# Gather with channels on partitions, spread the similarities by matmuls, and sum transposed squares on VectorE

### Which function is being tuned?

```python
y = einsum('nchw,dc->ndhw', gn(x), Wp) + bp            # 512 channels: 8 heads of 32 "point" and 32 "value"
# each head is split into 2 x 2 regions of 64 x 64 pixels, 64 centres (means of 8 x 8 pixels) per region
sim = sigmoid(alpha * (point/|point|) . (centre/|centre|) + beta)      # pixel x centre
max_v, max_i = sim.max(axis=2), sim.argmax(axis=2)
agg = centre_values.at[max_i].add(max_v * [value, 1]); agg = agg[:, :-1] / agg[:, -1:]
disp = max_v * agg[max_i]
x = x + einsum('nchw,dc->ndhw', disp, Wm) + bm
x = x + gn(x) * (1 + ...gate of 256 channels from the first DCT coefficients...)
```

### Which lines change?

The gather is turned round. Now the table `tab` (64 columns: two heads of 32 channels) is the weight and the one-hot rows `hot_t` are the 256 moving columns, so that channels lie on partitions at once: 12 matmuls of 256 columns in bank 6, alternating between the two halves of the output's partitions; the four transposes of the weighted rows go. The similarity must then be a row per pixel: its three bfloat16 parts, which the aggregation has anyway, are copied by ScalarE into `mvp` for two groups at a time, transposed by a DMA into `mvt`, and spread over 32 channels per head by 8 matmuls of 128 columns with a 0/1 selector `sel` as weight, into bank 3, the bank of the values; ScalarE copies that to `mvx`. The values therefore wait for this copy (`s_mx`). VectorE multiplies gathered rows and `mvx`, ScalarE makes `dh` from the product in SBUF; `dsq` is now the product itself. Gather, aggregation and spread follow one another on TensorE, after mixing.

The norms' four float32 products become four transposes of `ysq`; VectorE then sums 32 channels each from PSUM and applies the floor. The values' buffers go from five to four. The orders within a step change on ScalarE, VectorE and GpSimd, and everything after the gather comes one step sooner.

The constants and SP:

```diff
-GATHER = 21
-MIX = 22
-ADD = 23
+GATHER = 20
+MIX = 21
+ADD = 22
...
-SIGS = 20
+SIGS = 2
+PAIRS = 8
...
+            def transpose_mv(q):
+                sp.wait_ge(s_mp, upto(2 * q + 1))
+                sp.wait_ge(s_ex, upto(2 * (q - PAIRS) + 1))
+                sp.wait_ge(s_mt[q % 2], upto(q // 2 - 1, 16))
+                sp.dma_start_transpose(mvt[:, q % PAIRS, :], mvp[:, q % 2]).then_inc(s_mt[q % 2], 16)
...
                 if on(i - 3):
                     transpose_hot(i - 3)
+                if on(i - 4) and i % 2:
+                    transpose_mv((i - 4) // 2)
```

On GpSimd `dl` goes to the head of the step, and `table_rest` right behind the third part of the values:

```diff
+                if on(JD):
+                    pool.wait_ge(s_dh, upto(JD))
+                    pool.wait_ge(s_o, upto(before(JD)))
...
                 if on(G3):
                     pool.wait_ge(s_r1, upto(G3))
-                    pool.wait_ge(s_agg, upto(G3 - 1))
...
+                R = (i - 20) // GROUPS
+                if (i - 20) % GROUPS == 0 and 0 <= R < 4 * N:
+                    table_rest(R)
...
-                    pool.wait_ge(s_agg, upto(G2 - 2))
+                    pool.wait_ge(s_agg, upto(G2 - 1))
+                    pool.wait_ge(s_mp, upto(G2 - 1))
```

ScalarE's order becomes `dh`, copy of the spread, chunk squares, exponential, `yh`, `ysq`, then the totals (`JX` is `i - 20` here, `JD` is `i - 21`):

```diff
+                if on(JD):
+                    act.wait_ge(s_d, upto(JD))
...
+                    nc.scalar.activation(d_high[:, :, :], d_all[:, :, :], ACT.Copy).then_inc(s_dh, 1)
+                if on(JX):
+                    act.wait_ge(s_ex, upto(JX))
+                    act.wait_ge(s_d, upto(before(JX)))
...
+                    nc.scalar.activation(spread, x_bank[:, :], ACT.Copy).then_inc(s_mx, 1)
+                for n, c in units_at(i - 1):
+                    square_chunk(n, c)
+                if on(G2):
+                    act.wait_ge(s_z, upto(G2))
...
-                R = (i - 19) // GROUPS
-                if (i - 19) % GROUPS == 0 and 0 <= R < 4 * N:
-                    hold_totals(R)
-                if on(G1):
                     act.wait_ge(s_n2, upto(G1 - 1))
                     for m in range(M):
                         op = nc.scalar.activation(ysq[:, m], y_ps[:, m], ACT.Square, bias=b[:, m:m + 1])
                     op.then_inc(s_sq, 1)
...
+                R = (i - 19) // GROUPS
+                if (i - 19) % GROUPS == 0 and 0 <= R < 4 * N:
+                    hold_totals(R)
...
+                if on(G3):
+                    q, e = G3 // 2, G3 % 2
+                    act.wait_ge(s_v3, upto(G3))
+                    act.wait_ge(s_mt[q % 2], upto(q // 2 - 1, 16))
```

VectorE's order becomes row statistics, maximum, argument, one-hot rows, reciprocals, chunk sum, values, `yl`, add, weighting, norm sums:

```diff
+                    spread, d_all, _, _, g_bank, _ = weighted_set(J1)
+                    V.tensor_tensor(d_all[:, :, :].rearrange("p m f -> p (m f)"), g_bank[:, :], spread,
+                                    ALU.mult).then_inc(s_d, 1)
+                if on(G1):
+                    dve.wait_ge(s_n2, upto(G1))
+                    V.tensor_reduce(norm2[:, :], n_ps[:, :].rearrange("p (a c) -> p a c", c=CH), axis=AX.X,
+                                    op=ALU.add).then_inc(s_n2s, 1)
+                    dve.wait_ge(s_n2s, upto(G1))
+                    V.tensor_scalar(rnorm[:, :], norm2[:, :], NORM2_MIN, None, ALU.max).then_inc(s_nc, 1)
```

TensorE's order becomes similarities, projection, values, mixing, gather, aggregation, spread, transposes of squares (`JX` is `i - 19` here, the group that ScalarE copies one step later):

```diff
                 if on(G2):
                     b = G2 % 2
                     pe.wait_ge(s_vs, upto(G2 - 1))
+                    pe.wait_ge(s_mx, upto(JX - 1))
...
+                    for m in range(M):
+                        for part in range(PARTS):
+                            for j in range(2):
+                                kt = 2 * m + j
+                                op = mm(g_bank[64 * j:64 * j + 64, m * PX:(m + 1) * PX],
+                                        tab[:, J1 // GROUPS % 2, part, kt].rearrange("p j c -> p (j c)"),
+                                        hot_t[:, J1 % HOTS, kt], start=part == 0, stop=part == PARTS - 1)
...
+                if on(JX):
+                    q, e = JX // 2, JX % 2
+                    pe.wait_ge(s_mt[q % 2], upto(q // 2, 16))
+                    pe.wait_ge(s_vs, upto(min(G2, NG - 1)))
+                    pe.wait_ge(s_mx, upto(before(JX)))
...
+                    for m in range(M):
+                        for t in range(TILES):
+                            for j in range(2):
+                                h = HPM * m + 2 * j
+                                c = m * PX + t * P
+                                op = mm(x_bank[64 * j:64 * j + 64, c:c + P],
+                                        sel[:, e, t, h:h + 2].rearrange("p h c -> p (h c)"),
+                                        mvt[:, q % PAIRS, :], start=True, stop=True)
...
-                            c = HEADS * t + HPM * m
-                            op = mm(n_ps[:, c:c + HPM], ysq[:, m, t * P:(t + 1) * P], hsum[:, :, 0], start=True,
-                                    stop=True)
+                            c = (t * M + m) * P
+                            op = nc.tensor.transpose(n_ps[:, c:c + P], ysq[:, m, t * P:(t + 1) * P], ident[:, :])
```

More of the change, by code:

```diff
@@ L230, in cluster_block @@
         s_n2 = sem("norms")
+        s_n2s = sem("norms_summed")
         s_nc = sem("norms_guarded")
@@ L330, in lagged, with parts @@
             return i - lag if i - lag < late else i - lag - 1 if i - lag - 1 >= late else -1
-        second = [vals[:, 0].rearrange("p t h c -> p (t h c)")[:, 0:TILES * HEADS * CH], ysq, xh[:, 0], xl[:, 0], bank[1]]
-        sets = [(gath, dsq, dh, dl, bank[6]), second]
+        second = [vals[:, 0].rearrange("p t h c -> p (t h c)")[:, 0:M * PX], ysq, xh[:, 0], xl[:, 0], bank[1], bank[2]]
+        sets = [(mvx[:, :], dsq, dh, dl, bank[6], bank[3]), second]
         def whole(G):
-            return 0 if G % 2 == 0 else 4
-        def rest1(G):
-            return 1 if G % 2 == 0 else 3
+            return 0 if G % 2 == 0 else 3
+        def parts(G):
+            return slice(0, 3) if G % 2 == 0 else slice(1, 4)
         def weighted_set(J):
@@ L504, in _ @@
                                pattern=[[-1, P]], channel_multiplier=1)
+            for e in range(2):
+                rows = sel[:, e].rearrange("p t h c -> p (t h) c")
+                for part in range(PARTS):
+                    pool.affine_select(out=rows, in_=rows, compare_op=ALU.not_equal, fill=1.0,
+                                       base=-64 * e - 16 * part, pattern=[[-1, TILES * HEADS], [0, CH]],
+                                       channel_multiplier=1)
+                    pool.drain()
             gs = gsum[:, :].rearrange("p (j e) -> p j e", e=8)
@@ L1087, in _ @@
                     V.reciprocal(sig.rearrange("p t h -> p (t h)"), ez[:, G2 % 2]).then_inc(s_mv, 1)
-                if on(G1):
-                    dve.wait_ge(s_sq, upto(G1))
-                    for m in range(M):
-                        op = V.scalar_tensor_tensor(yl[:, m], y_ps[:, m], bpf[:, G1 // PER % 2, m:m + 1],
-                                                    yh[:, m].bitcast(F32), ALU.add, ALU.subtract)
-                    op.then_inc(s_yl, 1)
+                for n, c in units_at(i):
+                    pool_chunk(n, c)
                 if on(G2):
@@ L1245, in _ @@
                     op.then_inc(s_yp, 1)
-                if on(J1):
-                    pe.wait_ge(s_te[J1 % 4], upto(J1 // 4, 16 * TILES))
-                    pe.wait_ge(s_dh, upto(before(J1)))
-                    if J1 == late + 1:
-                        pe.wait_ge(s_hot[0], upto(NG - 1))
-                    weighted, g_bank = weighted_set(J1)[0], weighted_set(J1)[4]
-                    if J1 % GROUPS == 0:
-                        pe.wait_ge(s_tab, upto(J1 // GROUPS))
-                    for t in range(TILES):
-                        for kt in range(KT):
-                            c = t * 256 + kt * 64
-                            for part in range(3):
-                                op = mm(g_bank[:, c:c + 64], hot_t[:, J1 % HOTS, kt, t * P:(t + 1) * P],
-                                        tab[:, J1 // GROUPS % 2, part, kt].rearrange("p j c -> p (j c)"),
-                                        start=part == 0, stop=part == 2)
-                    op.then_inc(s_g, 1)
                 if on(G2):
@@ L1284, in _ @@
                 if on(J1):
-                    pe.wait_ge(s_d, upto(J1))
-                    for m in range(M):
-                        for t in range(TILES):
-                            c = t * 256 + m * P
-                            op = nc.tensor.transpose(g_bank[:, m * PX + t * P:m * PX + (t + 1) * P],
-                                                     weighted[:, c:c + P], ident[:, :])
-                    op.then_inc(s_dt, 1)
+                    pe.wait_ge(s_te[J1 % 4], upto(J1 // 4, 16 * TILES))
+                    pe.wait_ge(s_d, upto(before(J1)))
+                    if J1 == late + 1:
+                        pe.wait_ge(s_hot[0], upto(NG - 1))
+                    g_bank = weighted_set(J1)[4]
+                    if J1 % GROUPS == 0:
+                        pe.wait_ge(s_tab, upto(J1 // GROUPS))
+                    for m in range(M):
```

(4 more changed lines are left out.)

135 lines of the change are left out of this document (67 added, 68 removed).

### What does the profiler show before the change?

One profiled execution on the slowest core, in us unless ns is written; L12 is line 12 of the kernel. 1 busy time (PEld: TensorE's weight loads), 2 busy tenths in 40 slices (PEclk: granted clock), 3 DMA queues, 4 the chain that ended last, 5 costly groups with the idle time before them and its releaser, 6 DMA issues.

```text
span 4731.9 us, 140607 instructions
## 1 busy us (share of the span) xinstructions
PE 4446.1 (94%) x51792; PEld 4274.1 (90%) x51792; DVE 3600.0 (76%) x7894; ACT 2761.4 (58%) x7819; POOL 3080.0 (65%) x3517
## 2 busy tenths in 40 slices
PE   2888999999999999999999999999999999999992
PEld 2788999999999999999999999999999999999982
DVE  5766688887888878887788878888788877777763
ACT  5555566665666656665666656666566655555542
POOL 2454565666766677767667667667676766776662
PEclk8999999999999999999999999999999999999996
DMA  5544455576877767877777767788677775666668
GB/s 181 125 102 110 110 123 127 131 190 163 191 188 189 190 170 190 189 188 179 178 189 188 187 166 188 190 189 192 160 190 191 189 172 145 156 151 156 154 154 262
DMA packets 1824970, 802.44 MB, mean 170 GB/s; under 512 B 1629328, under 2 KB 1629728, under 8 KB 1824288
## 3 DMA queue, kind: packets, MB, share of 16 engines
q1 hardware_dynamic: 1824288, 793.44, 68.5%
HBM read 398.82 MB, written 260.05 MB: 139 GB/s over the span
## 4 chain that ended last, share of the span: by engine, by line
PE 80%; POOL 6%; issue 5%; POOLq 2%; DMA 2%; ACT 2%; DVE 2%; SPq 1%; ACTq 0%; DVEq 0%
PE bank L1150 54%; PE bank L1317 9%; PE bank L1258 7%; PE bank L1303 4%; PE bank L1289 4%; POOL xl L741 2%; POOL fin L701 1%; POOL vals L694 1%; POOL vals L750 1%; DMA chunk<-x 1%; DVE hot L1060 1%; DMA out<-fin 1%; DMA xr<-x 1%; POOL dl L758 0%; POOLq L596 0%
## 5 line engine op out<-in xcount | busy, mean ns | idle before, releaser
L741 POOL TENSOR_TENSOR xl<-xr,xh 128x512 fp32r<-128x512 f32 x512 | 654.7, 1279 | 1124.9 <-ACT xh L892 1110.4
L867 ACT ACTIVATE yh<-bank,bpf 128x256 fp32r<-128x256 f32 x1024 | 430.1, 471 | 1068.4 <-PE bank L1150 1068.4
L1050 DVE TENSOR_TENSOR gath<-bank,mv 128x512 f32<-128x512 f32 x503 | 347.8, 691 | 620.7 <-PE bank L1258 620.6
L1035 DVE TENSOR_REDUCE rank<-bank 128x8 f32<-128x512 f32 x1024 | 697.5, 689 | 99.4 <-PE bank L1150 77.2
L758 POOL TENSOR_TENSOR dl<-dsq,dh 128x512 fp32r<-128x512 f32 x503 | 656.0, 1304 | 78.6 <-ACT dsq L931 78.4
L1150 PE MATMUL bank<-xh,wph 128*128 128x256 f32 x2048 | 582.3, 284 | 78.3 <-POOL xl L741 46.0
L1060 DVE TENSOR_TENSOR hot<-bank,rank 128x512 bf16<-128x512 f32 x1024 | 654.4, 680 | 0.0
L1150 PE MATMUL bank<-ch,yh 128*128 128x256 f32 x2048 | 625.0, 305 | 0.0
L1150 PE MATMUL bank<-wph,xh 128*128 128x256 f32 x2048 | 612.3, 299 | 0.0
L908 ACT ACTIVATE dh<-bank 128x512 fp32r<-128x512 f32 x503 | 300.4, 597 | 476.2 <-PE bank L1289 475.8
L1150 PE MATMUL bank<-dh,wmh 128*128 128x256 f32 x2012 | 568.2, 282 | 10.2 <-POOL dl L758 10.2
(11 more groups left out here) (200 smaller groups left out, 12661.0 us busy)
## 6 DMA issues: line engine op xcount, KB each, us to landing
xr<-x SPq DMA_DIRECT2D x1024, 128.0 KB, 2.5
mixed<-xr SPq DMA_DIRECT2D x480, 256.0 KB, 2.6
chunk<-x SPq DMA_DIRECT2D x448, 256.0 KB, 4.0
fin<-mixed SPq DMA_DIRECT2D x448, 256.0 KB, 3.7
out<-fin SPq DMA_DIRECT2D x896, 128.0 KB, 3.4
xr<-x SPq DMA_DIRECT2D x64, 256.0 KB, 6.6
hot_t<-hot SPq DMA_TRANSPOSE x1024, 2.5
out<-hot_t SPq DMA_DIRECT2D x18, 512.0 KB, 6.0
```

Source lines behind the costliest of these rows:

```text
L741: pool.tensor_tensor(xl[:, G0 % 2], xr[:, G0 % SLOTS], xh[:, G0 % 2].bitcast(F32), ALU.subtract).then_inc(s_xl, 1)
L867: op = nc.scalar.activation(yh[:, m], y_ps[:, m], ACT.Identity, bias=b[:, m:m + 1])
L1035: op = V.tensor_reduce(rank[:, t], sims[t], axis=AX.X, op=ALU.max)
L1050: V.tensor_tensor(g_out.rearrange("p (a c) -> p a c", c=CH) if J1 >= late and J1 % 2 else gath[:, :].rearrange("p (a c) -> p a c", c=CH), ...
```

### How fast was the old version?

| | us |
|---|---|
| median of 3 runs | 4737.06 (4732.34 to 4737.7) |
| the profiled execution, its own time | 4733.63 |
| its span, first to last instruction | 4731.9 |
| PE busy / PEld busy | 4446.1 / 4274.1 |
| DVE busy / ACT busy / POOL busy | 3600.0 / 2761.4 / 3080.0 |
| q1 (all DMAs of the kernel), share of 16 engines | 68.5% |

### What was predicted before the run?

TensorE was taken to bound the kernel: from 4731.9 us, 399 less for shorter steps, 125 more at region ends and 15 less chunk waits gave 4443 span, 4448 us with 1.7 and 3.4 added; range 4320 to 4620.

### What happened to the run time?

The kernel now needs 3.9% less time.

The changed kernel takes 4553.34 us (median of 4 runs, 4546.97 to 4556.42); beside it on the same chip the kernel before takes 4736.35. The ratio is 0.9613, 95% interval 0.9597 to 0.963: 183 us less, where the prediction had 289 less and 4448 us. The time lies inside the range, in its upper half. The span is 4552.0 us. I go through the views in the order of the prediction.

The account below looks back on a forecast made before the run.

Parts of the forecast that it names:

- TensorE sets the step, and the step gets shorter: Steady step: TensorE, busy throughout, bounds it; 8.41 us falls to 7.60 (7.49 to 7.86), with VectorE equally long.
- New run and transposes: TensorE: gather, aggregation and spread in one run take 1.36 to 1.59 us; four transposes of squares take 0.53.
- The weight loads that were weighed and not charged: TensorE's spreading pairs: queued loads would cost 107 ns instead of 53, 0.21 us a step; not charged.
- 0.14 less in the dense blocks: TensorE: values and similarities no longer follow short matmuls or four-column sums, so up to 0.14 us less a step.
- The ring: Values wait for ScalarE's spread copy, behind `dh`, exponential and VectorE's sum: chain 2.7 us, values start at 2.87, so covered.
- rival 3: TensorE's values wait for ScalarE's spread copy; each 0.1 us beyond cover costs 49 us, 4845 at 0.8; chance 0.06.
- The wait of the floor on it adds some 0.1: VectorE: the norms' floor waits for the new sum over squares (0.61 us), adding some 0.1 us a step.
- Region ends, 3.5 more plus 0.4 for statistics: At 32 region ends, late totals copy and table stall TensorE 4.9 us against 1.44; statistics add 0.4; 125 us in all.
- SP, charged nothing: SP's queue: one more 128x128 DMA transpose every second step costs nothing, since x is loaded four steps ahead.
- no region loss: Region ends: ScalarE's copy early enough or POOL's wait absorbed, so 125 us less, 4323 us; chance 0.12.
- the DMA bound: Steady step: DMA engines become the bound, steps of 8.0 to 8.2 us, up to 4634 us; chance 0.10.
- overlap of the halves: TensorE: rival said array halves don't overlap at 256 columns or loads bind; step 8.46, 4870 us; chance 0.06 together.

Follow-up runs that it names:

- the experiment that put `dl` on top of it: Changed kernel with `dh` and the spread's copy moved to the end of ScalarE's step, floor still reading SBUF: 4723.62 us, ratio 0.9975.

### Why was the prediction right, and where its size was off?

- **TensorE sets the step, and the step gets shorter**: right. 8.41 to 7.76, forecast 7.60. 492 x 0.16 = 79 of the 105 us by which the forecast was too low. VectorE was no tie: it waits for TensorE in front of its sum.
- **New run and transposes**: right, 1.40 within 1.36 to 1.59 and 0.41 for 0.53. The weight loads that were weighed and not charged don't show: from the first of the eight spreading matmuls to the next block it is 0.33 (2344.02 to 2344.35). By the load figure of the Trainium skill's page "TensorE: Matmul & The Clock Gate", LDWEIGHTS, the estimate for loads that queue is 4 x 0.107 = 0.43, and the 0.33 doesn't agree. That the time which the prediction gave for loads alone, 4550, is so near the measured 4553 is chance.
- **0.14 less in the dense blocks**: half of it came, and as much was lost elsewhere. The values behind the projection cost 0.08 less (1.37 in the kernel with the norm half undone, worked out from its starts); the similarities behind the transposes stay at 1.50, and entering the narrow run from mixing costs 0.09 more (0.21 between the starts instead of 0.12).
- **The ring, "covered, by 0.2"**: this step failed. The chain to the end of the copy is 2.87, not 2.7, for the most part because the sum starts 0.31 after the similarities and not 0.17: I took that from a floor that waited behind four-column sums, and now four full transposes must end first. With the 0.15 from the copy's end to the values, which I left out, the values start 0.11 late in each step. This is rival 3 in small: by its own price, 49 us for each 0.1, 54 us. Cutting the ring gained 61.
- **"The wait of the floor on it adds some 0.1"**: this step failed too. Behind the sum I left the floor at the 0.17 that it took from PSUM. The operand moved from PSUM to SBUF, and nothing in the trace of before had told me to ask what else uses SBUF from beside VectorE. 90 us of held floors, of which 36 reached the time; 170 more in the experiment that put `dl` on top of it.
- **Region ends, 3.5 more plus 0.4 for statistics**: the order of waits and their causes as told; sum of the four steps over steady ones 6.1 (8.17 + 10.22 + 10.09 + 8.70 less 4 x 7.76), before 1.5: 4.6 more against 3.9. The excess is held floors: with the floor in PSUM the third and fourth steps fall from 10.09 and 8.70 to 9.79 and 7.79, and 3.3 is left. Of the steps that follow those four, the first three and the fifth take 7.87 to 8.04 in the changed kernel (medians), together some 0.8 over quiet ones. The last of them falls to 7.79 with the floor in PSUM; no run takes the other three apart. The late copy, which I named as the cause, gave back 48 when it was undone, and the gather's wait for the table stayed.
- **SP, charged nothing**: right at most by little. The waits of its queue, which are its spare time, fell from 1537 to 665 us, and a second set of transposes costs 87. What the first set costs isn't shown. **Chunk waits**: 9 less (39.4 to 30.5) where 15 was taken.
- **Rivals**: no region loss and the DMA bound didn't come (the engines bear 0.97 of a step); overlap of the halves is shown by 0.68 for 12 matmuls. Not slower, as forecast.

Ring and floor together are worth 97 of the 105 us of the miss: with both mended the kernel takes 4456, 8 from the 4448 that was predicted without them. That agreement is partly luck: its step is still 7.68 and not 7.60, some 39 us over 492 steps, and smaller losses elsewhere make up for it.

What stays open: why the similarities' matmuls, between the first and the last of their starts, take 1.39 us in nearly every step with the sum and its floor in PSUM, and in the changed kernel 1.35 in about half of the steps and 1.38 in the others; no run varied that alone.

### What carries over to other kernels?

When a value moves from PSUM to SBUF, ask who else is on VectorE's way there: a tiny instruction on a critical chain can take as long as the GpSimd instruction that runs beside it (here up to 1.31 us for 16 numbers), and its mean hides it; read minimum, median and maximum of the line. Cost a ring from the last instruction of the new form, not the old one, with every handover between engines in it, and treat a cover of 0.2 us as none. And when an edit that ought to help makes it slower, look for what it has newly placed side by side before giving it up: the same edit lost 170 us or gained 61, depending on where another operand lay.

### What did the runs show of the hardware that was not expected?

- A floor over 16 numbers a partition from SBUF to SBUF takes 174 to 1308 ns, by what GpSimd runs at that moment; in the kernel that differs only in this operand's place, in PSUM, it takes 174 to 177.
- The order in which matmuls for the two halves of the array are written made no difference at 256 columns: 0.68 us for 12, alternating or three by three.
- One more 128x128 DMA transpose every second step cost 0.34 us for each (87 us over 256), though the queue's share of the 16 DMA engines went only from 76.5% to 78.6% and SP's queue still waited 492 us in all: neither total told that it would cost.
